# Front of a two-graph kernel: G's weights prepared and multiplied first, rows normalised by VectorE, ReLU at the transpose's eviction

## The chip, the cores and the metric

The kernel runs on one NeuronCore of a Trainium2 chip. The metric is the device time of one execution in microseconds (us), the median of three runs. TensorE (PE) multiplies, VectorE (DVE), ScalarE (ACT) and GpSimd (POOL) work on tiles of 128 partitions, SyncE (SP) and the other engines issue DMA transfers. Engines run on their own queues, in order, and meet at semaphores.

## The reference, cut to what matters

x is 3327x256, padded here to 26 row tiles of 128; adj is 3327x3327 of zeros and ones. All is float32.

```python
h = maximum(layernorm(x), 0)                    # (x - mean) / sqrt(var + 1e-5), then ReLU
# first graph block
hW    = h @ W_sa                                # "H" below, 256 columns
s_l, s_r = hW @ a_sa[:256], hW @ a_sa[256:]     # left and right sums
e     = where(adj != 0, exp(-leaky_relu(s_l[:, None] + s_r[None, :], 0.01)), 0)
x_a   = (e / (sum(e, 1) + 1e-5)) @ hW
x_b   = adj @ (h @ W_gcnb) + b_gcnb             # "G" below: h @ [W_gcnb, Wa, Wb], 258 columns
gates = sigmoid([adj @ h, h] @ Wa.T + ba), the same with Wb, bb
x     = x + sigmoid(gate_a * x_a + gate_b * x_b)
# second graph block: two attention layers over maximum(layernorm(x), 0), added to x
```

## The kernel before

Each float32 operand of a large product is split into a high part (rounded to float32r) and a low part (the rest), and `product3` (L1104) multiplies high by high, high by low and low by high, over two halves k of the 256 rows: 6 matmuls for one 128-row result.

The **front** walks over 13 pairs of row tiles, one step p per pair. For each pair: layer norm statistics on VectorE with a power on GpSimd (`statistics` L724, `variances` L732 to L736, `inverse_root` L398, `scales` L742 to L748), done ahead for groups of tiles (0-1, 2-5, 6-9, 10-17, 18-25); normalisation with ReLU on ScalarE into HN (`normalise`, L445); four transposes on TensorE (`transpose0`, L1131); ScalarE's copy of the high part out of PSUM (L453) and VectorE's subtraction of the low part (L780, "split" below) into HT; then products: left sums (`WSL`, 6 matmuls), G (12 matmuls of 258 columns), H (12 matmuls of 260 columns, which carry right sums and gate columns too). ScalarE copies the high parts out (L459 left sums, L464 G, L469 H), VectorE subtracts the low parts (L787, L793, L794).

Beside this run the **units** of the first block's attention: unit n is one pair of source tiles for one block of 256 target rows: ScalarE's Prelu (L479) and Exp (L486), VectorE's mask with adj (L801), ScalarE's high part (L493), VectorE's low part (L807), and 20 matmuls (L1173 to L1177). From step 2 on each step of the front also holds one unit on TensorE. Afterwards 156 further units follow, and then the second block with its own written-out schedule, which the change does not touch.

The order on each engine is written out by hand: one loop over p per engine. In step p, TensorE has the transposes of pair p+1, left sums and G of pair p (`products_g`), H (`products_h`), and a unit; ScalarE has the high part of pair p+1, the unit's steps, the evictions, and last the normalisation of pair p+2; VectorE has the split of pair p+1, the subtractions, mask and low part, and at the end of some steps (`LN_STATS`, `LN_CHAIN`) the statistics of later tiles. In step 0 the transposes of pair 1 stand between G and H.

Ahead of the loop, VectorE makes the weights' parts (L757 to L774): two products of W_sa with the rows of a_sa, two reductions to the vectors WV, a copy of them into the weights' spare columns and into WSL, a high part of all 1040 weight columns (L770), and the low parts of WSL (L771) and of all columns (L774). TensorE waits for the last (`w_ready`) before any product. Columns 0 to 257 of each half are G's, 258 to 519 are H's with the added columns. The transfers are issued by SP in this order: x tiles 0-1, the weights, the rows of a_sa, x tiles 2-5, 6-13, 14-25, the biases.

PSUM results of the front rotate over four banks; `projected` makes TensorE wait until the bank's earlier content was evicted.

Of the kernel before, what the change touches and what calls it, by code (L numbers as in the profile page):

```python
# [5 lines left out]
F32 = mybir.dt.float32  # L6
F32R = mybir.dt.float32r
ALU = mybir.AluOpType
# [3 lines left out]
P = 128  # L12
# [3 lines left out]
D = 256  # L16
# [72 lines left out]
def two_graph_blocks(nc, xt, adjt, wx, rows, wst, out):  # L89
    ctx = ExitStack()  # L90
    with ctx:
# [3 lines left out]
        def sem(name):  # L95
            return ctx.enter_context(nc.semaphore(name))
# [71 lines left out]
        x_in = [sem(f"x_in{i}") for i in range(len(X_PARTS))]  # L168
        w_in = sem("w_in")
        const_in = sem("const_in")  # L170
        ident0 = sem("ident0")
# [266 lines left out]
        def _(act):  # L438
            def normalise(pr):
                act.wait_ge(ln_done, next(i for i, (t0, t1) in enumerate(LN_PARTS) if 2 * pr + 1 < t1) + 1)  # L440
                if pr:
                    act.wait_ge(tp_done, pr)
                for h in range(2):
                    t = 2 * pr + h
                    last = nc.scalar.activation(HN[:, h, :], X[:, t, :], ACT.Relu, scale=RSTD[:, t:t + 1],  # L445
                                                bias=NMR[:, t:t + 1])
                last.then_inc(hn_done, 1)
# [79 lines left out]

            normalise(0)
            transposed_high(0)
            normalise(1)  # L530
            for p in range(PAIRS):
                if 1 <= p < PAIRS - 1:
                    transposed_high(p + 1)
                if p >= 1:
                    leaky0(p - 1)
                left_sums(p)
                if p >= 1:
# [183 lines left out]
        def _(dve):  # L721
# [28 lines left out]

            dve.wait_ge(x_in[0], 16)
            statistics(0, 2)
            variances(0, 0, 2, 1)
            scales(0, 0, 2)
            dve.wait_ge(w_in, 32)
            for side in range(2):
                nc.vector.tensor_tensor(PEB[:, :, 0:D] if side == 0 else PAB[:, :, 0:D],  # L757
                                        WRAW0[:, :, GX:GX + D],
                                        AROW[:, side * D:(side + 1) * D].unsqueeze(1).broadcast_to([P, K, D]),
                                        ALU.mult).then_inc(wv_step, 1)  # L760
            dve.wait_ge(wv_step, 2)
            nc.vector.reduce_sum(WV[:, 0, :], PEB[:, :, 0:D], AX).then_inc(wv_step, 1)
            nc.vector.reduce_sum(WV[:, 1, :], PAB[:, :, 0:D], AX).then_inc(wv_step, 1)
            dve.wait_ge(wv_step, 4)
            nc.vector.tensor_copy(WRAW0[:, :, GX + D + 2:GX + D + 3], WV[:, 1, :].unsqueeze(2)).then_inc(wv_step, 1)
            nc.vector.memset(WRAW0[:, :, GX + D + 3:WC], 0.0).then_inc(wv_step, 1)
            nc.vector.tensor_copy(WSL[:, 0, :, :], WV[:, 0, :].unsqueeze(2).broadcast_to([P, K, P]))\
              .then_inc(wv_step, 1)
            dve.wait_ge(wv_step, 7)
            nc.vector.tensor_copy(WX[:, 0, :, :], WRAW0).then_inc(wv_step, 1)  # L770
            nc.vector.tensor_tensor(WSL[:, 1, :, :], WV[:, 0, :].unsqueeze(2).broadcast_to([P, K, P]),  # L771
                                    WSL[:, 0, :, :].bitcast(F32), ALU.subtract).then_inc(w_ready, 1)
            dve.wait_ge(wv_step, 8)
            nc.vector.tensor_tensor(WX[:, 1, :, :], WRAW0, WX[:, 0, :, :].bitcast(F32), ALU.subtract)\  # L774
              .then_inc(w_ready, 1)


            def transposed_low(pr):
                dve.wait_ge(hthi_done, pr + 1)
                nc.vector.tensor_tensor(HT[pr % 2][:, 1, :, :],  # L780
                                        PS[:, bank_of(pr, 0), :].rearrange("p (k n) -> p k n", k=K),
                                        HT[pr % 2][:, 0, :, :].bitcast(F32), ALU.subtract).then_inc(htlo_done, 1)

# [69 lines left out]

            transposed_low(0)
            dve.wait_ge(x_in[1], 16)
            statistics(2, 6)
            variances(1, 2, 6, 2)
            scales(1, 2, 6)
            for p in range(PAIRS):
                if 1 <= p < PAIRS - 1:  # L860
                    transposed_low(p + 1)
                g_low(p, 0)
                if p >= 1:
                    mask0(p - 1)
                g_low(p, 1)
                if p == 0:
                    transposed_low(1)
                h2_low(p, 0)
                if p >= 1:
# [227 lines left out]
        def _(pe):  # L1097
# [36 lines left out]

            def products_g(pr):
                ht = HT[pr % 2]
                pe.wait_ge(htlo_done, pr + 1)
                projected(turn(pr, 1))
                product3(PS[:, bank_of(pr, 1), 0:256], lambda a, k: WSL[:, a, k, :], lambda c, k: ht[:, c, k, :])\
                    .then_inc(sl_mm, 1)  # L1140
                for h in range(2):
# [39 lines left out]
            transpose0(0)  # L1181
            pe.wait_ge(w_ready, 2)
            for p in range(PAIRS):
                if 1 <= p < PAIRS - 1:
                    transpose0(p + 1)
                products_g(p)
                if p == 0:
                    transpose0(1)
                products_h(p)
                if p == 2:  # L1190
                    pe.wait_ge(ones_set, 2)
                if p >= 2:
                    unit0(p - 2)
# [231 lines left out]
```

## Time and profile before

| | |
|---|---|
| median of 3 runs | 1650.37 us (1650.23 to 1650.54) |
| the profiled execution | 1650.44 us, its span 1648.6 us |
| TensorE matmuls | 1570.8 us busy, 95% |
| VectorE | 1184.1 us, 72% |
| ScalarE | 1086.5 us, 66% |
| GpSimd | 996.7 us, 60% |

The span is what lies between the first and the last recorded instruction. Busy shares are averages over stages with different limits. A matmul's row shows its latency, while the next may start earlier, so the rate of a stream is read from the starts. Times in the timeline are from the span's start; a group of like instructions is one row with its count, and its second number is the time that it took together.

### The profile page before, as it was taken

The numbers are of one execution on the slowest core, as the hardware profiler recorded it, in microseconds if no ns is written. First come the engines' busy times: TensorE is split into PE (matmuls) and PEld (weight loads), VectorE is DVE, ScalarE is ACT, GpSimd is POOL, SyncE is SP. The second block draws the span as 40 slices with busy tenths as digits, with TensorE's granted clock in tenths as the row PEclk, the third lists the DMA queues.
The fourth block names the chain that finished last, engine by engine and source line by source line (L and its number), as shares of the span: only waits on it lengthen the run. The fifth ranks groups of instructions, "written<-read, shape, count | busy, mean of one in ns | idle before, by whom it ended". The sixth has DMA issues, their size and how long they took to land.

```text
span 1648.6 us, 34734 instructions
## 1 busy us (share of the span) xinstructions
PE 1570.8 (95%) x12902; PEld 1544.9 (94%) x12902; DVE 1184.1 (72%) x2138; ACT 1086.5 (66%) x2115; POOL 996.7 (60%) x874
## 2 busy tenths in 40 slices
PE   5899999999999999999999999989999999999984
PEld 5899999999999999999999999979999999999984
DVE  6556766766675677777777778746777777777774
ACT  4679898989984566666666666636666666666653
POOL 1112222222210588888888888827888888888886
PEclk9999999999999999999999999999999999999998
DMA  4124444554430133333333335412333333333332
GB/s 144 39 52 116 121 118 117 135 133 117 122 85 26 56 97 97 96 96 97 97 96 97 98 96 207 136 32 81 100 97 96 101 100 97 102 97 97 97 103 71
DMA packets 88665, 163.35 MB, mean 99 GB/s; under 512 B 9265, under 2 KB 19376, under 8 KB 88240
## 3 DMA queue, kind: packets, MB, share of 16 engines
q1 hardware_dynamic: 60624, 113.41, 23.3%
q0 software_dynamic: 24336, 44.31, 11.0%
q10 hardware_dynamic: 3536, 3.41, 0.6%
q8 instruction: 102, 1.67, 0.4%
q14 instruction: 67, 0.55, 0.1%
HBM read 147.99 MB, written 13.11 MB: 98 GB/s over the span
## 4 chain that ended last, share of the span: by engine, by line
PE 74%; POOL 10%; issue 8%; DVE 3%; ACT 3%; DMA 0%; POOLq 0%; DVEq 0%; SPq 0%; ACTq 0%
PE PS L1104 26%; PE PS L1302 8%; PE PS L1305 7%; PE PS L1304 7%; POOL FR L427 5%; PE PS L1177 5%; PE PS L1174 5%; PE PS L1176 5%; PE PS L1175 5%; PE PS L1173 5%; POOL X L420 4%; DVE AF L937 1%; ACT FR L600 1%; ACT ROW L620 1%; POOL PAB L420 0%
## 5 line engine op out<-in xcount | busy, mean ns | idle before, releaser
L1104 PE MATMUL PS<-FR,RB 128*128 128x256 f32 x4056 | 541.3, 283 | 9.4 <-DVE RB L987 5.4
L427 POOL TENSOR_TENSOR FR<-AF,FR 128x512 fp32r<-128x512 f32 x338 | 449.7, 1330 | 162.9 <-ACT FR L600 162.9
L1104 PEld LDWEIGHTS PS<-FR,RB 128*128 128x128 f32 x4056 | 501.8, 189 | 18.1 <-ACT X L582 10.7
L420 POOL TENSOR_TENSOR X<-X,ROW 128x512 f32<-128x512 f32 x294 | 397.1, 1351 | 70.4 <-ACT ROW L610 70.4
L1302 PE MATMUL PS<-FR,RA 128*128 128x256 f32 x1352 | 389.0, 288 | 26.1 <-POOL FR L427 26.0
L1305 PE MATMUL PS<-FR,RA 128*128 128x256 f32 x1352 | 379.7, 281 | 0.0
L1304 PE MATMUL PS<-FR,RA 128*128 128x256 f32 x1352 | 378.9, 280 | 0.0
L1302 PEld LDWEIGHTS PS<-FR,RA 128*128 128x128 f32 x1352 | 254.3, 188 | 37.8 <-POOL FR L427 35.5
L937 DVE TENSOR_TENSOR AF<-PS,AJ 128x512 f32<-128x512 f32 x338 | 231.3, 684 | 79.5 <-ACT PS L594 78.5
L393 POOL DMA_DIRECT2D STGT<-adjt x169 | 90.3, 535 | 295.9 <-PE PS L1177 295.9
L582 ACT ACTIVATE X<-PS 128x512 f32<-128x512 f32 x271 | 161.1, 595 | 159.0 <-DVE AF L912 154.4
L600 ACT ACTIVATE FR<-AF 128x512 fp32r<-128x512 f32 x338 | 214.0, 633 | 74.1 <-DVE AF L937 72.3
L1304 PEld LDWEIGHTS PS<-FR,RA 128*128 128x128 f32 x1352 | 254.8, 188 | 0.0
L1305 PEld LDWEIGHTS PS<-FR,RA 128*128 128x128 f32 x1352 | 254.7, 188 | 0.0
L912 DVE TENSOR_TENSOR AF<-PS,AF 128x512 f32<-128x512 f32 x286 | 196.3, 687 | 74.9 <-PE PS L1104 71.9
L947 DVE TENSOR_TENSOR AF<-PS,AF 128x512 f32<-128x512 f32 x312 | 212.1, 680 | 0.0
L594 ACT ACTIVATE PS<-X 128x512 f32<-128x512 f32 x294 | 174.2, 593 | 50.9 <-POOL X L420 50.1
L1173 PE MATMUL PS<-RA,FR 128*128 128x258 f32 x676 | 192.1, 284 | 2.0 <-DVE FR L807 2.0
L1177 PE MATMUL PS<-RB,STGT 128*128 128x258 f32 x676 | 192.9, 285 | 0.0
L1174 PE MATMUL PS<-RA,FR 128*128 128x256 f32 x676 | 192.3, 284 | 0.0
L1176 PE MATMUL PS<-RB,STGT 128*128 128x258 f32 x676 | 192.2, 284 | 0.0
L1175 PE MATMUL PS<-RA,FR 128*128 128x258 f32 x676 | 191.3, 283 | 0.0
(138 smaller groups left out, 2378.0 us busy)
## 6 DMA issues: line engine op xcount, KB each, us to landing
AJ<-adjt SPq DMA_DIRECT2D x338, 256.0 KB, 2.7
STGT<-adjt POOLq DMA_DIRECT2D x169, 256.0 KB, 3.0
xt_scratch<-ROW SPq DMA_DIRECT2D x12, 512.0 KB, 2.6
RB<-xt_scratch SPq DMA_DIRECT2D x12, 512.0 KB, 4.9
x_scratch<-X ACTq DMA_DIRECT2D x13, 256.0 KB, 2.2
ROW<-x_scratch SPq DMA_DIRECT2D x13, 256.0 KB, 3.3
out<-ROW SPq DMA_DIRECT2D x12, 256.0 KB, 3.3
X<-xt SPq DMA_DIRECT2D x1, 1536.0 KB, 11.4
```

The source lines that it names most:

```text
L420: nc.gpsimd.tensor_tensor(slot, slot, MB.unsqueeze(1).broadcast_to([P, 2, 256]), ALU.subtract)\
L427: nc.gpsimd.tensor_tensor(LO[g % 2], WA[g % 2], HI[g % 3].bitcast(F32), ALU.subtract)\
L937: nc.vector.tensor_tensor(WA[g % 2], PS[:, 2 + g % 2, :], ADJ[g % NADJ], ALU.mult).then_inc(mask_d, 1)
L1104: last = nc.tensor.matmul(out, stationary(a, k), moving(b, k), start=(k == 0 and i == 0), stop=(k == K - 1 and i == 2))
L1173: nc.tensor.matmul(e_to[:, 0:GX], e_hi, RA[:, j, 0:GX], start=first, stop=False)
L1174: nc.tensor.matmul(e_to[:, 0:D], e_hi, RA[:, j, GX:GX + D], start=False, stop=False)
L1175: nc.tensor.matmul(e_to[:, 0:GX], e_lo, RA[:, j, 0:GX], start=False, stop=final)
L1176: nc.tensor.matmul(a_to[:, 0:GX], adj, G[:, j, 0:GX], start=first, stop=False)
L1177: last = nc.tensor.matmul(a_to[:, 0:GX], adj, G[:, j, GX:2 * GX], start=False, stop=final)
L1302: nc.tensor.matmul(to, w_hi_, hi, start=(u == 0 and h == 0 and d == 0), stop=False, skip_group_check=True)
L1304: nc.tensor.matmul(to, w_hi_, lo, start=False, stop=False, skip_group_check=True)
L1305: last = nc.tensor.matmul(to, w_lo_, hi, start=False, stop=final, skip_group_check=True)
```

## The change

VectorE takes over the normalisation (as multiply and add, without ReLU); the ReLU is applied where the transposed pair leaves PSUM, by ScalarE for the high part and by a maximum within VectorE's split. G's weight columns are split first: their high part by ScalarE as its first instruction, the low part by VectorE. The preparation of the other weights moves behind the normalisation of pair 0, the statistics of tiles 2 to 5, the split of pair 0 and the normalisation of pair 1. TensorE does G of pair 0 first, then the transposes of pair 1, and then the left sums and H. In later steps VectorE normalises pair p+2 right behind the split of pair p+1; left sums stand ahead of G as before.

```diff
 sp:
-            sp.dma_start(AROW, rows[:, 0:2 * D]).then_inc(w_in, 16)
+            sp.dma_start(AROW, rows[:, 0:2 * D]).then_inc(row_in, 16)
 scalar:
-            def normalise(pr):   # Relu activation, scale=RSTD, bias=NMR
...
-                                     PS[:, bank_of(pr, 0), :].rearrange("p (k n) -> p k n", k=K), ACT.Copy)\
+                                     PS[:, bank_of(pr, 0), :].rearrange("p (k n) -> p k n", k=K), ACT.Relu)\
...
-            normalise(0)
+            act.wait_ge(w_in, 16)
+            nc.scalar.activation(WX[:, 0, :, 0:GX], WRAW0[:, :, 0:GX], ACT.Copy).then_inc(wg_hi, 1)
             transposed_high(0)
-            normalise(1)
             for p in range(PAIRS):
...
-                left_sums(p)
                 if p >= 1:
+                    left_sums(p)
                     exp0(p - 1)
                 g_high(p, 0)
                 g_high(p, 1)
                 if p == 0:
                     transposed_high(1)
+                    left_sums(0)
...
-                if p + 2 < PAIRS:
-                    normalise(p + 2)
 vector:
+            def normalise(pr):
+                dve.wait_ge(ln_done, next(i for i, (t0, t1) in enumerate(LN_PARTS) if 2 * pr + 1 < t1) + 1)
+                if pr:
+                    dve.wait_ge(tp_done, pr)
+                for h in range(2):
+                    t = 2 * pr + h
+                    last = nc.vector.tensor_scalar(HN[:, h, :], X[:, t, :], RSTD[:, t:t + 1], NMR[:, t:t + 1],
+                                                   ALU.mult, ALU.add)
+                last.then_inc(hn_done, 1)
             def transposed_low(pr):
-                nc.vector.tensor_tensor(HT low, PS, HT high, ALU.subtract)
+                nc.vector.scalar_tensor_tensor(HT low, PS, 0.0, HT high, ALU.max, ALU.subtract)
...
+            dve.wait_ge(x_in[0], 16)
+            statistics(0, 2)
+            variances(0, 0, 2, 1)
+            scales(0, 0, 2)
+            normalise(0)
+            dve.wait_ge(wg_hi, 1)
+            nc.vector.tensor_tensor(WX[:, 1, :, 0:GX], WRAW0[:, :, 0:GX], WX[:, 0, :, 0:GX].bitcast(F32),
+                                    ALU.subtract).then_inc(wg_ready, 1)
+            dve.wait_ge(x_in[1], 16)
+            statistics(2, 6)
+            variances(1, 2, 6, 2)
+            transposed_low(0)
+            dve.wait_ge(row_in, 16)
+            # the two products of W_sa with a_sa
+            scales(1, 2, 6)
+            normalise(1)
+            # reductions, WSL, and the high and low parts of columns GX:WC only -> w_ready
             for p in range(PAIRS):
                 if 1 <= p < PAIRS - 1:
                     transposed_low(p + 1)
+                if 1 <= p < PAIRS - 2:
+                    normalise(p + 2)
...
                 if p == 0:
                     transposed_low(1)
+                    normalise(2)
 tensor:
-            pe.wait_ge(w_ready, 2)
+            pe.wait_ge(wg_ready, 1)
             for p in range(PAIRS):
                 if 1 <= p < PAIRS - 1:
                     transpose0(p + 1)
+                pe.wait_ge(htlo_done, p + 1)
+                if p >= 1:
+                    products_l(p)               # left sums, taken out of products_g
                 products_g(p)
                 if p == 0:
                     transpose0(1)
+                    pe.wait_ge(w_ready, 2)
+                    products_l(0)
                 products_h(p)
```

## Rows read from the trace of the kernel before

**Rows 1.** Busy time by stretch: stretch, length, engines' busy (instructions touching it), clock, DMA.
```profile
28.00:28.50 0.50, 0.50 (x4) 0.50 (x4) 0.43 (x3) 0.50 (x2) 0.00 (x0) 1.00 0.00 0
29.50:30.00 0.50, 0.50 (x7) 0.50 (x6) 0.50 (x2) 0.08 (x1) 0.00 (x0) 1.00 0.00 0
44.00:52.00 8.00, 7.10 (x46) 7.10 (x47) 5.25 (x16) 3.26 (x8) 0.00 (x0) 0.79 0.00 1
80.00:100.00 20.00, 20.00 (x170) 19.99 (x169) 10.64 (x27) 15.32 (x39) 1.59 (x3) 1.00 0.20 49
112.00:116.00 4.00, 2.04 (x13) 1.86 (x12) 2.59 (x4) 4.00 (x10) 0.53 (x1) 0.82 0.44 113
```

**Rows 2.** DMA issues, 0 to 40 us: median us to landing is last.
```profile
X<-xt SPq DMA_DIRECT2D x1, 1024.0 KB, 8.2
AJ<-wx SPq DMA_DIRECT2D x1, 516.0 KB, 4.2
X<-xt SPq DMA_DIRECT2D x1, 512.0 KB, 6.2
```

**Rows 3.** Timeline, 1 to 14 us: start, duration, engine, line; idle before and its releaser.
```profile
1.22 0.64 SPq L297 DMA_DIRECT2D AJ<-wx  x1
...
2.53 1.74 SPq L300 DMA_DIRECT2D X<-xt  x3
...
6.67 1.09 ACT L445 ACTIVATE AF<-X,LNT 128x256 f32<-128x256 f32 x2 [4.64 <-DVE LNT L748]
...
8.80 0.69 DVE L762 TENSOR_REDUCE COL<-PEB 128x2 f32<-128x512 f32 x1
...
10.20 0.28 DVE L767 CAST FR<-COL 128x256 fp32r<-128x256 f32 x1
...
10.52 0.70 DVE L770 CAST WX<-AJ 128x1040 fp32r<-128x1040 f32 x1
...
11.47 1.23 DVE L774 TENSOR_TENSOR WX<-AJ,WX 128x1040 fp32r<-128x1040 f32 x1
...
13.22 1.40 DVE L724 BATCH_NORM_STATS2 ROW<-X 128x6 f32<-128x256 f32 x4
...
13.45 1.62 PE L1104 MATMUL PS<-FR 128*128 128x256 f32 x6 [4.46 <-DVE FR L780]
```

**Rows 4.** Timeline, 14 to 30 us.
```profile
14.87 2.78 PE L1104 MATMUL PS<-WX,FR 128*128 128x258 f32 x12
...
15.32 1.02 POOL L398 TENSOR_TENSOR LNT<-LNT,COL 128x4 f32<-128x4 f32 x1 [9.54 <-DVE LNT L735]
...
17.23 1.09 ACT L445 ACTIVATE AF<-X,LNT 128x256 f32<-128x256 f32 x2 [7.61 <-DVE LNT L748]
...
20.91 2.97 PE L1104 MATMUL PS<-WX,FR 128*128 128x260 f32 x12 [1.41 <-DVE FR L780]
...
24.19 1.08 ACT L445 ACTIVATE AF<-X,LNT 128x256 f32<-128x256 f32 x2
...
24.73 1.40 DVE L724 BATCH_NORM_STATS2 ROW<-X 128x6 f32<-128x256 f32 x4
...
28.64 0.68 DVE L780 TENSOR_TENSOR FR<-PS,FR 128x512 fp32r<-128x512 f32 x1
...
29.81 0.68 DVE L801 TENSOR_TENSOR AF<-AF,STGT 128x512 f32<-128x512 f32 x1
```

**Rows 5.** Timeline, 34 to 45 us.
```profile
34.19 0.67 DVE L780 TENSOR_TENSOR FR<-PS,FR 128x512 fp32r<-128x512 f32 x1
...
36.31 0.68 DVE L801 TENSOR_TENSOR AF<-AF,STGT 128x512 f32<-128x512 f32 x1
...
44.90 1.89 PE L1104 MATMUL PS<-WX,FR 128*128 128x260 f32 x12 [2.88 <-DVE FR L780]
```

**Rows 6.** Groups by line with their shapes, whole span: count, busy us, mean ns.
```profile
L837 DVE SCALAR_TENSOR_TENSOR PEB<-PS,COL,PAB 128x256 f32<-128x256 f32 x26 | 11.3, 478 | 0.2 <-ACT PAB L504 0.2
...
L787 DVE TENSOR_TENSOR RB<-PS,RB 128x258 fp32r<-128x258 f32 x26 | 10.9, 423 | 13.0 <-ACT RB L464 12.8
```

More of the change, by code:

```diff
@@ L169, in two_graph_blocks @@
         w_in = sem("w_in")
+        row_in = sem("row_in")
+        wg_hi = sem("wg_hi")
+        wg_ready = sem("wg_ready")
         const_in = sem("const_in")
@@ L438, in _ @@
         def _(act):
-            def normalise(pr):
[L440 to L447, printed above, removed]
             def transposed_high(pr):
@@ L535, in _ @@
                     leaky0(p - 1)
-                left_sums(p)
-                if p >= 1:
+                    left_sums(p)
                     exp0(p - 1)
@@ L749, in scales @@
                   .then_inc(ln_done, 1)
[L751 to L775, printed above, removed]
+            def normalise(pr):
[7 more added lines that the diff above has]
+                last.then_inc(hn_done, 1)
@@ L778, in transposed_low @@
             def transposed_low(pr):
                 dve.wait_ge(hthi_done, pr + 1)
-                nc.vector.tensor_tensor(HT[pr % 2][:, 1, :, :],
-                                        PS[:, bank_of(pr, 0), :].rearrange("p (k n) -> p k n", k=K),
-                                        HT[pr % 2][:, 0, :, :].bitcast(F32), ALU.subtract).then_inc(htlo_done, 1)
+                nc.vector.scalar_tensor_tensor(HT[pr % 2][:, 1, :, :],
+                                               PS[:, bank_of(pr, 0), :].rearrange("p (k n) -> p k n", k=K), 0.0,
+                                               HT[pr % 2][:, 0, :, :].bitcast(F32), ALU.max, ALU.subtract)\
+                  .then_inc(htlo_done, 1)
@@ L857, in _ @@
             variances(1, 2, 6, 2)
-            scales(1, 2, 6)
+            transposed_low(0)
+            dve.wait_ge(row_in, 16)
+            for side in range(2):
+                nc.vector.tensor_tensor(PEB[:, :, 0:D] if side == 0 else PAB[:, :, 0:D],
+                                        WRAW0[:, :, GX:GX + D],
+                                        AROW[:, side * D:(side + 1) * D].unsqueeze(1).broadcast_to([P, K, D]),
+                                        ALU.mult).then_inc(wv_step, 1)
+            scales(1, 2, 6)
+            normalise(1)
+            dve.wait_ge(wv_step, 2)
+            nc.vector.reduce_sum(WV[:, 0, :], PEB[:, :, 0:D], AX).then_inc(wv_step, 1)
+            nc.vector.reduce_sum(WV[:, 1, :], PAB[:, :, 0:D], AX).then_inc(wv_step, 1)
+            dve.wait_ge(wv_step, 4)
+            nc.vector.tensor_copy(WRAW0[:, :, GX + D + 2:GX + D + 3], WV[:, 1, :].unsqueeze(2)).then_inc(wv_step, 1)
+            nc.vector.memset(WRAW0[:, :, GX + D + 3:WC], 0.0).then_inc(wv_step, 1)
+            nc.vector.tensor_copy(WSL[:, 0, :, :], WV[:, 0, :].unsqueeze(2).broadcast_to([P, K, P]))\
+              .then_inc(wv_step, 1)
+            dve.wait_ge(wv_step, 7)
+            nc.vector.tensor_copy(WX[:, 0, :, GX:WC], WRAW0[:, :, GX:WC]).then_inc(wv_step, 1)
+            nc.vector.tensor_tensor(WSL[:, 1, :, :], WV[:, 0, :].unsqueeze(2).broadcast_to([P, K, P]),
+                                    WSL[:, 0, :, :].bitcast(F32), ALU.subtract).then_inc(w_ready, 1)
+            dve.wait_ge(wv_step, 8)
+            nc.vector.tensor_tensor(WX[:, 1, :, GX:WC], WRAW0[:, :, GX:WC], WX[:, 0, :, GX:WC].bitcast(F32),
+                                    ALU.subtract).then_inc(w_ready, 1)
             for p in range(PAIRS):
@@ L1140, in products_g @@
                     .then_inc(sl_mm, 1)
+            def products_g(pr):
+                ht = HT[pr % 2]
                 for h in range(2):
```

4 lines of the change are left out of this document (1 added, 3 removed).

## The prediction

> **What bounds the kernel now.** I first read the busy times over 20 us stretches: from 80 to 100 us TensorE is busy 20.00 of 20.00 us, VectorE 10.64 and ScalarE 15.32 [rows 1]. There the front loop (one pair of row tiles per step, 6.5 us each) runs at TensorE's speed, and whatever comes earlier on TensorE's queue comes earlier at the end as well. The change touches the stretch ahead of this, so I followed the chain of waits through 0 to 45 us and then the timeline of the same stretch. The reader is to see three things in it. (1) Until 13.45 us TensorE does nothing but four transposes: it waits for VectorE, which has prepared all weights in one piece, ending with the 1.23 us subtraction at 11.47, and only then splits the first transposed pair [rows 3]. (2) From there to 34 us the chain runs through waits on the small engines: the second chain of row statistics ends at 17.2, the second normalisation on ScalarE follows it, the products for H start at 20.91, the third normalisation starts on ScalarE only at 24.19, and the step's split of the next pair on VectorE only at 28.64 [rows 4]. (3) At 42 to 44.9 us TensorE stands still again for 2.88 us, since a statistics chain lies on VectorE's queue ahead of the split for which TensorE waits until 44.90 [rows 5]. From 44.90 on TensorE is the bound, apart from a shorter wait of the same kind near 66 us and a pause after 112 us [rows 1], both far behind the change.
>
> The sum is made against the profiled execution: 1650.44 us with a span of 1648.6, so 1.84 us lie outside the span and are left alone. The median of the runs is 1650.37, 0.07 less, so a difference in span carries over to the median as it is.
>
> **The change part by part.** *Arrival of data.* The second x transfer (512 KB) is issued as the first of the three at 2.53 and lands 6.2 us later, at 8.73; the weights land 4.2 us after 1.22, at 5.4 [rows 2, 3]. The queue of SP is unchanged. Before, VectorE read these rows of x at 13.22, so the landing was hidden; now VectorE waits for it.
>
> *ScalarE's new copy of G's weights* (2x258 elements) costs 0.60 us like its other 512-wide copies. It runs 5.4 to 6.0, while ScalarE waits for nothing else until 6.67 [rows 3], so it costs nothing; with that cover gone it would cost its 0.60.
>
> *Normalisation on VectorE* has no row of its own. The nearest row below is the 128x256 cast from SBUF, 0.28 us (about 0.21 from start to start), the nearest above the 128x258 tensor_tensor, 0.42 us (0.34 from start to start) [rows 3, 6]. A per-partition operand adds about 0.05: the scalar_tensor_tensor with one takes 0.478 where the plain form takes 0.423 [rows 6]. I take 0.33 us, 0.25 from start to start, since the 128x1040 cast at 0.70 us against 1.23 for the subtraction of that shape [rows 3] shows that one-source operations from SBUF are the cheaper kind. A pair then holds VectorE for 0.50, with ends 0.42 and 0.75; ScalarE paid 1.08 [rows 4].
>
> The Trainium skill ("VectorE: DVE Perf Modes", "The perf-mode tier table") states that fp32 tensor_scalar and copies out of SBUF handle two elements per cycle and tensor_tensor one. The two rows of 1040 elements agree; a tensor_scalar of this width is in no row. By it the pair costs what I take; if it were to fail, the sum below would be 2.2 instead of 3.0 us.
>
> *ReLU in the transposes' eviction:* ScalarE's copy becomes a ReLU of equal shape, and VectorE's split becomes a scalar_tensor_tensor with a constant: 0.68 each as before, at most 0.05 more (row above) on the four splits that lie on the path. I take nothing, upper end 0.2.
>
> *New order on VectorE, step by step.* First statistics until 6.64 as before. Normalise(0) 6.67 to 7.2; transposes from 7.3 to 8.4; ScalarE's eviction until 9.0. VectorE subtracts G's weights (0.69) until 7.9 and waits for x until 8.75. Statistics of four tiles: the POOL power came 2.10 after their start (13.22 to 15.32) and takes 1.02 [rows 3, 4], so it runs 10.85 to 11.87. Meanwhile the split of pair 0 runs at 10.76 to 11.44, and the products for G start at about 11.55, where TensorE before began at 13.45. VectorE's two weight products (2 x 0.61) lead to 11.97+0.61 = 12.58, the four small scaling steps take 0.79 (the power ended at 16.34, ScalarE began at 17.23, less 0.10 for the handoff to VectorE), normalise(1) runs 13.38 to 13.88. Then the old weight chain: from 8.80 to 10.52 it took 1.72 up to the cast, so the cast stands at 15.60; it now has 524 elements instead of 1040, 0.42 by interpolation between 0.28 and 0.70; the last subtraction is about 0.70 instead of 1.23. It ends at 16.97. TensorE, which finished G's products at 14.3 and the transposes of pair 1 at 15.3, waits for this until 17.05.
>
> Left sums take 1.42 to the next product (13.45 to 14.87), so the products for H start at 18.47 against 20.91: 2.44 ahead. Their 2.97 us end at 21.44. Two new waits lie beside this and cost nothing: H's second product needs the left sums evicted (18.7+0.4, needed at 19.9), and its first needs the split of pair 1 (18.2).
>
> *The step after.* Statistics(6,10) start 0.86 after H's end, at 22.30 (24.73 before); the split of pair 2 comes 3.91 later, 26.21 (28.64 before, 2.43 ahead). Then normalise(3) now sits between this split and the mask: mask 0 at 27.64, 29.81 before: 2.17 ahead. This carries over to the next split, 34.19-2.17 = 32.02. Before, the stretch from 34.19 to the next mask at 36.31 took 2.12, because ScalarE's normalise (1.08) had delayed the transposes and the products; now those are done in time, and the mask comes 0.60+0.50+0.33 = 1.43 after the split: 33.45, or 2.86 ahead. Statistics, power, split and TensorE's start behind it follow the mask as they did: 42.04 against 44.90.
>
> *TensorE's clock.* Later, matmuls of 256 to 260 columns start every 0.12 us (170 in 20 us) [rows 1]; G's 12 took 2.78 us, 0.22 each after the last one's tail [rows 4]. The first rate is that of 2.4 GHz, the second that of 1.2. Four matmuls touch the half microsecond at 28.0 and seven that at 29.5 [rows 1], so the rate rose near 29, some 3.7 us after the stream had begun anew behind the normalisation that ended at 25.27 [rows 4]; the granted clock reads 1.00 in both. With the new order the stream is unbroken from 17.05, so I expect the fast rate near 21, which takes about 0.15 off H's end. Sum: 2.86+0.15 = **3.0 us**. From 42 us on nothing absorbs it; normalise sits in VectorE's wait of over 1 us for G's evictions, and ScalarE only gains.
>
> **Forecast:** 1650.37-3.0 = 1647.4 us.
>
> **Rivals.** *A, the forecast's mechanism*, own range 1646.9 to 1648.4: plus 3 x 0.25 for three pairs of normalise on the path at the upper price and 0.2 for the splits, minus 0.5 where TensorE is fast sooner. *B, a slow spell of the clock goes or comes.* After the pause before 44.90 the granted clock was 0.79 over 44 to 52 us, which is 8 x 0.21 = 1.7 us lost in a spell at half rate; over 112 to 116 it was 0.82 with TensorE busy half of it [rows 1]. The pause stays 2.6 us long, so I expect the spell; if it falls out, 1645.7. If instead the unchanged shorter wait near 66 us, which had none, gets one, 1649.1. A new pause of 2 us ahead of 26.2 may bring a spell too, which costs under 0.3 there since VectorE leads.
>
> The Trainium skill ("TensorE: Matmul & The Clock Gate", "What's actually happening") says that the watch on TensorE's activity runs freely and does not start anew with the kernel, so that equal kernels differ in their number of slow matmuls. By it either sign of B is open by luck of position; the three runs within 0.31 us of each other speak against much luck here.
>
> *C, the transfer binds.* If x's second part lands later than 8.73, all that follows moves one for one; were it as late as the third part, issued about 3.1 and landing 8.2 later at 11.3 [rows 2], 2.6 of the 3.0 us are gone: 1650.0. Against it: the landing is measured, under the same issue order. *D, the change doesn't shorten:* the lead is lost before TensorE becomes the bound, if the stop at 42 us hung on something fixed in time; the x transfers are through long before that and nothing else is so fixed, so little speaks for it: 1650.4. *E, slower:* TensorE does not reach the fast rate in the broken stream. Place: 21 to 46 us. Price: products of 0.22 instead of 0.12 us. Step 1's H, begun at 26.9, ends at 29.8; four transposes take about 0.9, step 2's 30 products 6.7, unit 0's 20 products 4.3, transposes 0.9 and step 3's first 18 products 4.0, so that step 3's H begins at 46.6 and not at 44.90: +1.7, so 1652.1. It decides once TensorE is still slow at 31 us. Against it: the unbroken stretch from 17.05 to about 24 is longer than any before it.
>
> **Numbers.** A 0.56; B without the spell 0.14, with another 0.09; C 0.07; D 0.05; E 0.04; 0.05 for what isn't listed, half on either side. 0.2% is 3.3 us, about what a measurement of this kernel tells from no change; it lies at 1647.07, within A's own range. Faster by over that: 0.25 of A's 0.56, all of B's 0.14, and 0.03, 0.42. Slower by over 0.2%, above 1653.7, is half of E (slow beyond 46 us) and half the unlisted: 0.05. Within: 0.53. The range 1645.2 to 1650.2 takes in A, both B and C.
>
> **What would show it.** The scalar and vector rows at 5.4 (weights' copy), a statistics row starting at 8.7 (C if later), normalise rows of 0.28 to 0.42, TensorE's first product at 11.55, H's products at 18.5, the split of pair 3 at 32.0, the mask at 33.4 and TensorE's restart at 41.9; then the same order shifted by 3 us, granted clock below 1 once near 43 to 48 and once near 110 to 115. The forecast is wrong if TensorE's restart stands within 1 us of 44.9, or if the restart is early and the end isn't.

## The result, and the profile after

The changed kernel takes 1645.90 us, the median of 18 runs (1643.61 to 1649.0), against 1649.25 us for the kernel before in 18 runs of its own (1647.38 to 1650.54). The ratio is 0.9979 with a 95% interval of 0.9973 to 0.9986, which is 3.5 us less (2.3 to 4.5). Forecast were 1647.4 us, 3.0 less than the 1650.37 of before's first three runs; before's median over 18 runs lies 1.1 lower than that, so the differences are compared and not the times. Single runs of one kernel lie up to 5 us apart, much more than the first three runs of before showed, so most of what follows is read from starts in the profiles. These too differ, by up to 0.6 us between profiles of one kernel (below, "Both kernels once more"), and a smaller difference is not told by one pair of profiles.

The profiled execution took 1646.19 us with a span of 1644.4, 4.2 less than before's 1648.6. Its page, part 1 (busy us, share of the span, count):

```profile
PE 1568.1 (95%) x12902; PEld 1542.5 (94%) x12902; DVE 1191.8 (72%) x2165; ACT 1074.2 (65%) x2090; POOL 998.1 (61%) x874
```

VectorE has gained 7.7 us of work and ScalarE lost 12.3; TensorE has the same 12902 matmuls. The timeline of the changed kernel (start, duration, engine, line; in brackets the idle time before and what ended it) answers to [rows 3 to 5]:

```profile
5.50 0.63 ACT L522 ACTIVATE WX<-AJ 128x516 fp32r<-128x516 f32 x1 [3.46 <-DMA AJ<-wx]
...
8.80 1.41 DVE L715 BATCH_NORM_STATS2 ROW<-X 128x6 f32<-128x256 f32 x4 [0.89 <-DMA X<-xt]
...
11.63 2.92 PE L1113 MATMUL PS<-WX,FR 128*128 128x258 f32 x12 [3.10 <-DVE FR L755]
...
17.19 1.04 PE L1113 MATMUL PS<-FR 128*128 128x256 f32 x6 [2.14 <-DVE WX L863]
...
18.46 2.97 PE L1113 MATMUL PS<-WX,FR 128*128 128x260 f32 x12 [0.23 <-DVE FR L755]
...
26.20 0.68 DVE L755 SCALAR_TENSOR_TENSOR FR<-PS,FR 128x512 fp32r<-128x512 f32 x1
26.80 0.72 DVE L749 TENSOR_SCALAR AF<-X,LNT 128x256 f32<-128x256 f32 x2
26.94 1.98 PE L1113 MATMUL PS<-WX,FR 128*128 128x260 f32 x12 [2.89 <-DVE FR L755]
27.44 0.42 DVE L763 TENSOR_TENSOR RB<-PS,RB 128x258 fp32r<-128x258 f32 x1
27.78 0.68 DVE L777 TENSOR_TENSOR AF<-AF,STGT 128x512 f32<-128x512 f32 x1
...
33.72 0.68 DVE L777 TENSOR_TENSOR AF<-AF,STGT 128x512 f32<-128x512 f32 x1
...
42.31 2.97 PE L1113 MATMUL PS<-WX,FR 128*128 128x260 f32 x12 [2.70 <-DVE FR L755]
...
64.67 1.72 PE L1113 MATMUL PS<-WX,FR 128*128 128x260 f32 x12 [1.46 <-DVE FR L755]
...
111.36 0.36 PE L1184 MATMUL PS<-RA,FR 128*128 128x258 f32 x1 [1.96 <-DVE FR L783]
```

In the kernel before, H of step 5 and unit 12 stand at:

```profile
67.44 1.73 PE L1104 MATMUL PS<-WX,FR 128*128 128x260 f32 x12 [1.44 <-DVE FR L780]
...
114.21 0.36 PE L1173 MATMUL PS<-RA,FR 128*128 128x258 f32 x1 [1.96 <-DVE FR L807]
```

Called the restart below is TensorE's start on H of step 3, behind its pause. The reader is to see that the lead is there from the start and grows a little: H of step 0 starts at 18.46 instead of 20.91 [rows 4], the restart at 42.31 instead of 44.90 [rows 5], H of step 5 at 64.67 instead of 67.44. Three pauses of over 1 us remain between H of step 0 and H of step 5, each ended by VectorE's split (L755): 2.89, 2.70 and 1.46 us. Unit 12 starts at 111.36 against 114.21, so 2.85 us of lead enter the long part of the kernel. The second block's first weight products start at 1084.45 against 1088.62, 4.17 ahead, and from there the spans run alike. The missing 1.3 us is TensorE's clock. A spell below is a stretch of the front in which the granted clock is near 0.5, that is 1.2 GHz. The changed kernel by stretch (length, busy us and instructions of PE, PEld, DVE, ACT, POOL, then granted clock):

```profile
18.00:22.00 4.00, 3.77 (x21) 3.54 (x20) 1.66 (x7) 1.21 (x4) 0.00 (x0) 0.58 0.22 70
28.00:32.00 4.00, 4.00 (x23) 4.00 (x22) 3.37 (x11) 3.09 (x8) 0.00 (x0) 0.57 0.02 4
42.00:46.00 4.00, 3.69 (x19) 3.69 (x20) 3.37 (x11) 1.29 (x3) 0.00 (x0) 0.59 0.00 0
112.00:116.00 4.00, 4.00 (x36) 4.00 (x35) 2.91 (x5) 4.00 (x10) 0.53 (x1) 1.00 0.13 20
```

Behind the pause at 109 to 111 us the clock stayed at 2.4 GHz, where the kernel before fell to 1.2 GHz (0.82 over 112 to 116, [rows 1]). On the other side the changed kernel has a slow spell at 18 to 22 and one at 28 to 32 which before didn't have.

### The profile page after: what moved, and what is told of

The parts are those of the page before. It is cut to its first block, busy times and chain, and to the rows that moved or that the text cites. A ratio compares the mean times of both kernels' runs of the same rounds, so it can differ in the third digit from the quotient of the medians.

```text
span 1644.4 us, 34736 instructions
## 1 busy us (share of the span) xinstructions
PE 1568.1 (95%) x12902; PEld 1542.5 (94%) x12902; DVE 1191.8 (72%) x2165; ACT 1074.2 (65%) x2090; POOL 998.1 (61%) x874
## 4 chain that ended last, share of the span: by engine, by line
PE 73%; POOL 11%; issue 8%; DVE 4%; ACT 3%; DMA 0%; POOLq 0%; SPq 0%; DVEq 0%; ACTq 0%
PE PS L1113 25%; PE PS L1318 7%; PE PS L1321 7%; PE PS L1320 7%; POOL FR L430 5%; PE PS L1188 5%; PE PS L1185 5%; PE PS L1187 5%; PE PS L1186 5%; PE PS L1184 5%; POOL X L423 5%; DVE AF L946 1%; ACT FR L591 1%; ACT ROW L611 1%; POOL PAB L423 0%
## 5 line engine op out<-in xcount | busy, mean ns | idle before, releaser
L1113 PEld LDWEIGHTS PS<-FR,RB 128*128 128x128 f32 x4056 | 501.9, 189 | 18.2 <-ACT X L573 10.9
```

The source lines that it names most:

```text
L1113: last = nc.tensor.matmul(out, stationary(a, k), moving(b, k), start=(k == 0 and i == 0), stop=(k == K - 1 and i == 2))
```

## The experiments

I hold that the lead comes from the order on VectorE's queue ahead of H of step 0 and that the remaining pauses are that queue as well. The rivals are that ScalarE's freedom is what counts, and that the clock makes the difference. Unless another is named, kernels are edits of the changed one; "before" in a ratio is the kernel before, run on the same chip.

**The new order alone.** ScalarE keeps the normalisation with the ReLU, at the places of the kernel before; VectorE's order is the changed one.

```diff
-            normalise(0); normalise(1); normalise(2); normalise(p + 2)   # VectorE
+            normalise(0)          # ScalarE, behind the copy of G's weights
             transposed_high(0)
+            normalise(1)
...
                 h2_high(p, 1)
+                if p + 2 < PAIRS:
+                    normalise(p + 2)
```

> The new order alone (G's weights first, the other weights behind), with ScalarE still normalising with the ReLU, as before. Theory (the lead comes from VectorE's weight chain standing later and shorter): H's first product near 18.0 us, the mask of unit 0 near 26.6, TensorE's restart behind the third statistics chain near 41.7, which is 3.2 us ahead of before's 44.90 and even 0.6 ahead of the changed kernel's 42.31, since VectorE is spared three pairs of 0.65 us; time 1646 us or less. Rival (both halves are needed, since ScalarE's normalise holds up the transposes): restart at 43.5 or later, time about 1648.

1645.61 us, ratio 0.9986 (0.9978 to 0.9995). The timeline:

```profile
26.02 0.68 DVE L779 TENSOR_TENSOR AF<-AF,STGT 128x512 f32<-128x512 f32 x1
...
30.40 0.67 DVE L758 TENSOR_TENSOR FR<-PS,FR 128x512 fp32r<-128x512 f32 x1
...
32.53 0.68 DVE L779 TENSOR_TENSOR AF<-AF,STGT 128x512 f32<-128x512 f32 x1
...
41.12 2.97 PE L1110 MATMUL PS<-WX,FR 128*128 128x260 f32 x12 [2.87 <-DVE FR L758]
...
64.76 1.73 PE L1110 MATMUL PS<-WX,FR 128*128 128x260 f32 x12 [1.43 <-DVE FR L758]
```

The restart is 3.78 us ahead of before, 1.2 more than in the first profile of the whole change and 0.6 to 1.2 more than in its four profiles. So the theory holds, and more strongly than expected: with the new order in place, moving the normalisation to VectorE costs about 1 us at this point. It does not show at the end of this profile, since in it the clock was at 1.2 GHz through nearly all of 40 to 47 us, and by 64.76 the extra lead was gone:

```profile
40.00:47.00 7.00, 5.88 (x27) 5.88 (x28) 5.16 (x16) 2.49 (x5) 0.00 (x0) 0.52 0.00 1
```

The two ratios, 0.9986 and 0.9979, have overlapping intervals; which of the two kernels is faster these runs do not tell. That the order alone gives a gain they do show.

**The normalisation alone.** The kernel before with `normalise` on VectorE and the ReLU at the eviction; the weights' order is unchanged.

```diff
-                                     PS[:, bank_of(pr, 0), :]..., ACT.Copy)   # ScalarE's high part
+                                     PS[:, bank_of(pr, 0), :]..., ACT.Relu)
...
                     transposed_low(p + 1)
+                if 1 <= p < PAIRS - 2:
+                    normalise(p + 2)      # VectorE
```

> The normalisation on VectorE and the ReLU at the eviction alone, with the order of the weights as before. Theory: TensorE's first product stays at 13.45 us, H starts near 20.5, the mask of unit 0 stays near 29.8, the restart comes near 44.4, 0.5 us ahead of before; time 1649 us, not to be told from before. Rival (freeing ScalarE is half of the gain or more): restart at 43.5 or earlier, time 1647.5 or less.

1647.89 us, ratio 0.9998 (0.9989 to 1.0007): no change that can be told, as the theory said. At the restart the theory missed by 1 us: 43.35, 1.55 ahead and not 0.5, which is what the rival said (43.5 or earlier). Against before's second profile, with its restart at 44.45, it is 1.1 ahead.

```profile
19.88 2.60 PE L1107 MATMUL PS<-WX,FR 128*128 128x260 f32 x12 [1.41 <-DVE FR L778]
...
43.35 2.27 PE L1107 MATMUL PS<-WX,FR 128*128 128x260 f32 x12 [2.72 <-DVE FR L778]
```

H of step 0 is 1.0 ahead at 19.88 (0.4 ahead of before's second profile), and the transposes no longer wait for ScalarE. The halves give 3.78 and 1.55, together 5.3 where the whole gives 2.6. That both shorten the same stretch, and that what VectorE carries for the one lies on the path of the other, fits these numbers; beyond them it is argued. Of the 1.5 us that still stand at 65.90, none is seen in the median; in the profile, 1.8 us are lost behind 1100 us, where the clock was at 0.57 to 0.91 between 1596 and 1608, a place that the edit does not touch. Whether that happens in most runs stays open.

**Scaling steps behind the split.** The four small steps that wait for GpSimd's power go behind the next split of a transposed pair.

```diff
                     transposed_low(p + 1)
+                if p - 1 in LN_CHAIN:
+                    scales(LN_CHAIN[p - 1], *LN_PARTS[LN_CHAIN[p - 1]])
                 if 1 <= p < PAIRS - 2:
                     normalise(p + 2)
...
-                    scales(i, *LN_PARTS[i])
```

> The changed kernel, with the four small scaling steps of a statistics chain (which wait for GpSimd's power) moved on VectorE's queue behind the next split of a transposed pair. Theory (TensorE's pauses before 26.94, 42.31 and 64.67 us are VectorE's queue order, nothing else): the pauses of 2.9, 2.7 and 1.5 us shrink to under 1 each, and the time falls by 3 to 5 us below the changed kernel, to about 1642. Rival (TensorE is bound by ScalarE's and VectorE's work per step, so the pause only moves): less than 1.5 us of gain.

1641.14 us, ratio 0.9962 (0.9950 to 0.9975). How much less than the changed kernel this is depends on the measure: the medians are 4.8 us apart and the spans of the profiles 5.1, the two ratios to before only 2.8, with intervals that just touch (0.9973 to 0.9975). All five runs (1640.51 to 1641.84) lie below the fastest of the changed kernel's 18 (1643.61). Two starts of H and that of unit 12:

```profile
24.35 1.71 PE L1114 MATMUL PS<-WX,FR 128*128 128x260 f32 x12 [1.02 <-DVE FR L755]
...
38.63 1.72 PE L1114 MATMUL PS<-WX,FR 128*128 128x260 f32 x12 [0.18 <-DVE FR L755]
...
106.21 0.36 PE L1185 MATMUL PS<-RA,FR 128*128 128x258 f32 x1 [1.96 <-DVE FR L783]
```

The pauses of 2.89 and 2.70 are 1.02 and 0.18, and none is left near 64. The restart comes 3.7 us earlier and unit 12 5.2 us; 0.34 of each can be put to x, which landed earlier in this profile (the statistics start at 8.46 instead of 8.80). The granted clock is 1.00 over the whole of 20 to 120 us:

```profile
20.00:120.00 100.00, 93.78 (x764) 91.76 (x763) 71.41 (x212) 66.16 (x164) 13.36 (x20) 1.00 0.17 43
```

Nothing else was touched, so the pauses were VectorE's queue: the split had its operands (in the changed kernel ScalarE's half for the split at 26.20 had ended at 22.54) and stood behind steps that waited for GpSimd. What the spells that are gone add to the gain, this run does not separate.

**Matmuls in the pauses.** 59 matmuls that nobody reads keep TensorE busy where it paused. They write into the PSUM bank of the running sum of adj times G, beside it, and the kernel's result is then not the reference's; all other work is as in the changed kernel.

```diff
+            def filler(n):
+                for i in range(n):
+                    nc.tensor.matmul(PS[:, 3, 260:512], WX[:, 0, 0, 0:P], WX[:, 0, 0, 0:252], start=True, stop=True,
+                                     skip_group_check=True)
...
                 products_g(p)
+                filler({1: 18, 3: 18, 5: 9}.get(p, 0))
...
+                filler(14 if n == UNITS - 1 else 0)
                 unit0(n)
```

> The changed kernel, with extra matmuls of 252 columns that nobody reads, into unused columns of a PSUM bank, where TensorE pauses in the front: 18 before H of step 1, 18 before H of step 3, 9 before H of step 5, 14 before unit 12. Theory (the difference between the two profiles beyond 2.6 to 2.8 us, and the spread of single runs, are spells at 1.2 GHz that follow the pauses): no granted clock below 1 between 22 and 120 us, starts behind the pauses unchanged within 0.3 us, median 1 to 1.5 us below the changed kernel, spread of the runs narrower. Rival (the clock has nothing to do with it): median unchanged or later.

1644.50 us in 11 runs (1643.23 to 1644.88), ratio 0.9977 (0.9968 to 0.9986). The median is 1.4 below the changed kernel's, as expected, and so is the profile's span with 1643.1 (1.3 below); the ratio is only 0.0002 below the changed kernel's 0.9979, so by that measure no gain can be told. The runs span 1.65 us, where the changed kernel's span 5.4 and the 11 runs of the new order alone, measured beside these, 5.4 as well. The profile from 22 to 120 us, and the restart with unit 12:

```profile
22.00:120.00 98.00, 94.79 (x781) 93.36 (x780) 67.85 (x202) 61.73 (x153) 12.68 (x19) 1.00 0.17 41
```
```profile
41.77 1.73 PE L1113 MATMUL PS<-WX,FR 128*128 128x260 f32 x12 [0.62 <-DVE FR L755]
...
109.51 0.36 PE L1189 MATMUL PS<-RA,FR 128*128 128x258 f32 x1 [0.33 <-DVE FR L783]
```

With no pause there is no slow spell. The restart is 0.54 earlier than in the changed kernel's profile, more than the 0.3 expected; here H of step 0 ran partly at the fast rate (12 products in 2.25 us). From the restart to unit 12 it takes 67.74 us where the changed kernel takes 69.05, so the clock is worth about 1.3 us there. It is also what spreads the runs of the changed kernel: the 8 of 18 whose mean granted clock was 0.994 or 0.995 took 1643.61 to 1644.68 us, the 10 at 0.991 to 0.993 took 1645.88 to 1649.0.

**One more tensor_scalar per pair.** Its result goes to a scratch tile.

```diff
+                    if h == 0:
+                        nc.vector.tensor_scalar(SCR[:, :], X[:, t, :], RSTD[:, t:t + 1], NMR[:, t:t + 1],
+                                                ALU.mult, ALU.add)
                     last = nc.vector.tensor_scalar(HN[:, h, :], ...
```

> The changed kernel with one more tensor_scalar per pair of row tiles (same input, written to a scratch tile that nobody reads), 0.33 us of VectorE each. Theory (three pairs, 1, 3 and 4, lie on the path to TensorE's restart of step 3, the others beside it): H of step 1 0.6 to 0.7 later (27.6), the restart 1.0 later (43.3), starts from 64 us on 1.0 later and no more although seven further pairs follow. Rival (VectorE is not on the path): restart within 0.3 of 42.31. Rival (VectorE binds every step): 3 us or more at the end of the front.

1647.06 us, ratio 0.9992 (0.9983 to 1.0001).

```profile
42.76 2.92 PE L1117 MATMUL PS<-WX,FR 128*128 128x260 f32 x12 [3.04 <-DVE FR L759]
...
65.31 1.72 PE L1117 MATMUL PS<-WX,FR 128*128 128x260 f32 x12 [1.46 <-DVE FR L759]
```

The restart is 0.45 later than in the changed kernel's first profile, H of step 5 and unit 12 (112.00) 0.64, not 1.0. Counted from the start of the statistics of tiles 2 to 5 (8.58 here), which takes out when x landed, the restart is 0.7 to 0.9 later than in the four profiles of the changed front, near the 1.0 of three pairs; how many of them show these profiles cannot tell. H of step 1 did not move (26.75 against 26.94), as here H of step 0 took 2.67 us instead of 2.97. From step 5 on nothing is added by the later pairs, as the theory had it, and both rivals are out.

**Late scaling steps, with x tiles 2 to 5 first.** On top of the late scaling steps:

```diff
             sp.dma_start(X[:, 0:2, :], xt[:, 0:2, :]).then_inc(x_in[0], 16)
+            sp.dma_start(X[:, 2:6, :], xt[:, 2:6, :]).then_inc(x_in[1], 16)
             sp.dma_start(WRAW0[:, :, 0:GX + D + 2], wx).then_inc(w_in, 16)
...
-            # subtraction of G's low weights, ahead of statistics(2, 6)
+            # the same, behind variances(1, 2, 6, 2)
```

> The kernel with late scaling steps, and in addition x tiles 2 to 5 transferred ahead of the weights, their statistics ahead of the subtraction of G's low weights on VectorE. Theory (the queue of VectorE from the landing of that transfer at 8.7 us on sets everything behind): the four statistics start near 7.2 instead of 8.5 to 8.8, normalise(1) near 12.5 instead of 13.05 to 13.39, H near 17.5, all later starts 0.7 to 0.9 earlier, time near 1640.3. Rival (the weights now land too late, and their high part on ScalarE holds up the rest): G's first product later than 11.5 us and no gain.

1641.94 us, ratio 0.9954 (0.9939 to 0.9968), not to be told from 0.9962 without the move.

```profile
17.61 2.97 PE L1115 MATMUL PS<-WX,FR 128*128 128x260 f32 x12 [0.29 <-DVE FR L756]
...
38.46 1.73 PE L1115 MATMUL PS<-WX,FR 128*128 128x260 f32 x12 [0.20 <-DVE FR L756]
```

The rival did not come: G's first product stands at 10.74. The theory's 17.5 for H did, 0.7 earlier than the 18.30 of the kernel with late scaling alone, but only 0.17 of it is left at 38.46: H ran at 1.2 GHz (2.97 us for 12), where without the move it took 2.46. The transfer is on the path up to H of step 0, and in this profile the clock took its gain.

**Late scaling steps, ScalarE normalising.**

> New order and late scaling steps, but with ScalarE normalising. Theory (with the pauses gone, ScalarE's normalise of 1.08 stands just ahead of the transposes, VectorE's pair of 0.65 just ahead of the mask, and the two prices nearly cancel): start of H in step 3 within 0.6 us of the 38.63 with VectorE's normalise, time within 1 us of 1641.1. Rival (moving the normalisation is what the gain rests on once the pauses are gone): 1.5 us or more slower.

1639.85 us in 4 runs, ratio 0.9949 (0.9935 to 0.9963), the lowest of all.

```profile
37.08 1.73 PE L1111 MATMUL PS<-WX,FR 128*128 128x260 f32 x12 [0.34 <-DVE FR L758]
...
104.69 0.36 PE L1182 MATMUL PS<-RA,FR 128*128 128x258 f32 x1 [2.05 <-DVE FR L785]
```

Step 3's H is 1.55 ahead of the version with VectorE's normalise, where within 0.6 was expected, and unit 12 1.52. So in the profiles the normalisation is better placed on ScalarE also without the pauses, once the order is the new one. In time the two are 1.3 us apart, with intervals that overlap, so that this is the faster kernel is likely and not shown.

**The same with x tiles 2 to 5 first.**

> New order, ScalarE normalising, late scaling steps, and x tiles 2 to 5 transferred first with their statistics ahead of G's low weights. Theory (ScalarE's normalise costs nothing net, the earlier transfer gives 0.5 to 0.8 us up to H of step 0 but most of that is lost again where ScalarE's normalise comes last on its queue): H of step 0 near 17.1, H of step 3 within 0.5 us of 37.08, time near 1639.7, not to be told from the kernel without the transfer's move. Rival (the landing of x binds): H of step 3 near 36.3, time near 1639.

1641.47 us, ratio 0.9955 (0.9941 to 0.9969).

```profile
9.87 1.09 PE L1139 MATMUL PS<-IDN,AF 128*128 128x128 f32 x4 [9.87 <-ACT AF L449]
...
37.83 1.72 PE L1112 MATMUL PS<-WX,FR 128*128 128x260 f32 x12 [0.34 <-DVE FR L759]
```

Both expectations missed: the first transposes start at 9.87 instead of 8.11, H of step 0 at 18.51 and not 17.1, and H of step 3 is 0.75 later. ScalarE's first instruction is the copy of G's weights, which now land later (it starts at 8.11 instead of 6.35), and normalise(0) stands behind it on ScalarE's queue.

**The price of a per-partition operand.** Twenty operations at the end of VectorE's program, otherwise the changed kernel:

```diff
+                    lambda: nc.vector.tensor_scalar(dst, src, RSTD[:, 0:1], NMR[:, 0:1], ALU.mult, ALU.add),
+                    lambda: nc.vector.tensor_scalar(dst, src, 1.5, 0.5, ALU.mult, ALU.add),
+                    lambda: nc.vector.tensor_scalar(dst, src, RSTD[:, 0:1], None, ALU.mult),
+                    lambda: nc.vector.tensor_copy(dst, src),
+                    lambda: nc.vector.tensor_tensor(dst, src, src, ALU.add),
```

> The changed kernel with 20 operations more at the very end of VectorE's program, each 128x256 fp32 from and to SBUF, one waiting for the other: tensor_scalar with two per-partition operands, with two constants, with one per-partition operand, a copy, and a tensor_tensor, four times each. Theory (a per-partition operand keeps an operation at one element per cycle): 0.40 us with per-partition operands, 0.28 with constants and for the copy, 0.42 for tensor_tensor. Rival (the 0.40 of normalise comes from the tiles' places or from neighbours): 0.28 with per-partition operands as well.

Groups by line with their shapes (count | busy us, mean ns of one):

```profile
L1113 DVE TENSOR_TENSOR BIAS<-AF 128x256 f32<-128x256 f32 x4 | 1.7, 424 | 0.1
L1109 DVE TENSOR_SCALAR BIAS<-AF,LNT 128x256 f32<-128x256 f32 x4 | 1.6, 409 | 0.1
L1111 DVE TENSOR_SCALAR BIAS<-AF,LNT 128x256 f32<-128x256 f32 x4 | 1.4, 352 | 0.1
L1110 DVE TENSOR_SCALAR BIAS<-AF 128x256 f32<-128x256 f32 x4 | 1.2, 294 | 0.1
```

Two operands take 409 ns, one 352, none 294 (and the copy the same 294): steps of 57 and 58, so the theory that such an operand bars the faster form has the wrong shape, and the rival's 0.28 with such operands did not come either. The width decides it:

> The same twenty operations at the end of VectorE's program, 512 wide. At 256 wide they took 0.409 us with two per-partition operands, 0.352 with one, 0.294 with constants and as a copy, 0.424 as tensor_tensor. Theory (each per-partition operand is a fixed 0.058 on top of two elements per cycle): 0.427+0.115 = 0.54 with two, 0.49 with one, 0.43 with constants. Rival (the operand slows each element): 0.66 or more with two.

```profile
L1113 DVE TENSOR_TENSOR AF<-AF 128x512 f32<-128x512 f32 x3 | 2.1, 692 | 0.1
L1111 DVE TENSOR_SCALAR AF<-AF,LNT 128x512 f32<-128x512 f32 x3 | 1.5, 485 | 0.1
L1112 DVE COPY AF<-AF 128x512 f32<-128x512 f32 x3 | 1.3, 427 | 0.1
L1109 DVE TENSOR_SCALAR AF<-AF,LNT 128x512 f32<-128x512 f32 x2 | 1.1, 546 | 0.1
L1110 DVE TENSOR_SCALAR AF<-AF 128x512 f32<-128x512 f32 x2 | 0.9, 427 | 0.1
```

At twice the width the steps are 58 and 61 ns, and 256 elements more cost 133 to 137 ns in every one-source form, 268 in tensor_tensor. The price is fixed per operand, and the form stays the fast one.

**Both kernels once more.**

> The changed kernel once more, for a second profile. Theory (spells at 1.2 GHz stand where pauses and the chip's own rhythm happen to meet): up to 64 us every start stands within 0.5 us of the first profile, but at least one spell stands elsewhere or is missing. Rival (spells are fixed by the program): the same spells at the same places within 0.3 us.

> The kernel before once more, for a second profile. Theory: H of step 0 at 20.9 and the restart of step 3 at 44.9 within 0.5 us, the spells at 46 and 114 us partly elsewhere or missing, the span different by what these spells cost, 1.3 to 1.7 us each. Rival: the same spells, the same span within 0.3 us.

The changed kernel's second profile has its restart at 42.13 and the same slow stretches (0.57 over 28 to 32, 0.59 over 42 to 46, 1.00 over 112 to 116), span 1644.1: the rival's case. Before's second has the spells at 46 and 114 us again, span 1648.2, and this restart:

```profile
44.45 1.75 PE L1104 MATMUL PS<-WX,FR 128*128 128x260 f32 x12 [2.87 <-DVE FR L780]
```

Its H of step 0 stands at 20.29, 0.62 before the first profile's and so outside the 0.5 expected. But the kernel with the twenty operations is the changed kernel up to its last microseconds, and it gave a third profile of that front, with another pattern and a span of 1646.9:

```profile
42.06 2.97 PE L1129 MATMUL PS<-WX,FR 128*128 128x260 f32 x12 [2.73 <-DVE FR L756]
...
65.77 1.72 PE L1129 MATMUL PS<-WX,FR 128*128 128x260 f32 x12 [1.46 <-DVE FR L756]
```
```profile
41.00:49.00 8.00, 6.94 (x35) 6.94 (x36) 5.66 (x18) 1.29 (x3) 0.00 (x0) 0.57 0.00 0
113.00:117.00 4.00, 4.00 (x23) 4.00 (x22) 2.91 (x5) 3.80 (x9) 0.08 (x1) 0.57 0.08 23
```

The restart is in place, H of step 5 is 1.1 us later behind a spell of about twice the length (from the restart to unit 12 it takes 70.41 us), and there is a second spell at 113. The kernel with the 512-wide operations is a fourth profile of that front: restart at 41.76, clock 1.00 over 28 to 32 and over 112 to 116, 0.57 over 42 to 46. So spells are often, but not always, in the same places for one program. Over the four profiles the statistics of tiles 2 to 5, which wait for x, start at 8.80, 8.61, 8.67 and 8.46 and the restart stands at 42.31, 42.13, 42.06 and 41.76: most of what these starts differ by is when x landed. The rule of the Trainium skill that the forecast cited ("TensorE: Matmul & The Clock Gate", "What's actually happening"), that the watch runs freely and equal kernels differ in it, agrees with this third profile and with the 5.4 us between the changed kernel's runs; two equal profiles alone would not have shown it.

## Why the prediction held, and where it did not

*Arrival of data and G first.* The weights' copy ran at 5.50 (forecast 5.4), the statistics started at 8.80 (8.75), G at 11.63 (11.55). The landing at 8.73, read off the DMA row [rows 2], was the right start of the sum, and the transfer was on the path, as the run with x moved first shows, which took 0.7 us off H. Rival C, a later landing, did not come.

*VectorE's queue up to H.* The cast stood at 15.76 (15.60) with 0.43 us (0.42), TensorE began at 17.19 (17.05), H at 18.46 (18.47), its end at 21.43 (21.44). That H agrees to 0.01 is partly luck. The forecast took it to follow the left sums, 1.42 behind 17.05, and the wait for the split of pair 1 (18.2) to cost nothing. In the run the left sums were done early, and H waited 0.23 us for that split, which ran until 18.41; at the slow rate the left sums, 1.42 behind 17.19, would have put H at 18.61.

*The step after.* Split of pair 2 at 26.20 (26.21), mask 0 at 27.78 (27.64), mask 1 at 33.72 (33.45), restart at 42.31 (42.04 before the clock's term).

*The term that was mis-sized: the normalise pair.* The forecast took 0.33 us for one and 0.50 for the pair; measured were 0.407 and 0.64 (26.80 to 27.44). It read the price of one per-partition operand off the scalar_tensor_tensor row [rows 6], but the instruction has two: 0.294+2x0.058 = 0.41. Three pairs cost 0.4 us more than forecast, within the ends that were kept. The forecast weighed the rule of the Trainium skill ("VectorE: DVE Perf Modes", "The perf-mode tier table") as if it made the pair cost 0.50. The constant-operand rows at two widths agree with the rule (256 elements more cost 133 ns, against 268 for tensor_tensor); it is the operands, not the rate, that made up the difference.

*The clock's term was wrong.* The fast rate was expected near 21 us and worth 0.15. It was there at 17.19 already (six left sums in 1.04 us instead of 1.62), and then the clock fell to 0.58 over 18 to 22, so H took its full 2.97: the term is 0. Without it and with the dearer pairs the lead at the restart was 2.6 and not 3.0. The forecast also said that a spell behind a new pause near 26 us would cost under 0.3 there: the one over 28 to 32 cost nothing that can be told, as from H of step 1 (26.94) to the restart it takes 15.37 us with it and 15.39 in the fourth profile, which has none.

*Rival B came in part.* The spell at 42 us stayed, as forecast, but the one at 114 fell out, of which the forecast said only that it would be there ("once near 110 to 115"). That is 1.3 us, and brings the profiled difference to 4.2; the medians, over many runs, differ by 3.35. So the forecast's 3.0 came with a restart lead of 2.6 and a piece from the clock on top that it had not added: the mechanism held, but that the total fell so near is in part luck. That the clock matters is shown by the filler run. Why it spared this place in three of four profiles of the changed front is open. The forecast also argued from three runs within 0.31 us that luck played little part; 18 runs spread over 3.2 us say otherwise.

*What the forecast never asked.* It counted ScalarE's freedom as a gain of 0.7 between the split at 34.19 and the mask at 36.31 [rows 5]. The gain is there: from split to mask 1.57 us instead of 2.13 with ScalarE's normalise. But the same move puts 0.77 us ahead of TensorE's start on the left sums (17.19 against 16.42) and a pair of 0.64 ahead of mask 0, which comes 1.76 later than with the order alone. Summed up, the move costs 1.2 us at the restart in these two profiles, 0.6 to 1.2 over all four. The net of the whole change was forecast well while half of it works against the other.

Rivals D and E did not come. The restart led and nothing absorbed it before 112 us, and TensorE was at 2.4 GHz between its spells.

## What to carry to other kernels

On a queue that is worked in order, an instruction that waits for another engine delays the ready one behind it: look at each pause of the bound engine, ask whether the releasing instruction itself was ready earlier, and move what waits behind it. Here that gave 4.8 us by the medians and 2.8 by the ratios, about as much again as the change under study. Cost each half of a change by itself, as a half that brings a start forward alone can cost beside the other. And where the clock of TensorE falls behind pauses, compare starts in several profiles, and take many runs before a difference of a few microseconds is believed.

## What was not expected of the hardware

A per-partition operand costs 57 to 61 ns on VectorE at either width (256 or 512), and the form stays the one that takes 0.52 to 0.54 ns per element: tensor_scalar from SBUF in fp32 took 294, 352 and 409 ns at 256 elements with none, one and two. Pauses of 1.96 to 2.9 us were in many profiles followed, or already accompanied, by a stretch at 1.2 GHz; behind the restart it cost about 1.3 us. With the late scaling steps, where no pause was longer than about 1 us between 20 and 104 us, there was none there. A pause is no sure sign: with late scaling and ScalarE normalising, TensorE paused 2.33 us before 27.49 and the clock stayed at 1.00, and with the normalisation alone it fell to 0.59 over 20 to 22 us behind pauses of 0.54 and 1.41. And TensorE's granted clock reads 1.00 where G's products of the kernel before run at the rate of 1.2 GHz (12 in 2.78 us from 14.87 on, [rows 4]), so in the first microseconds the rate must be read from the starts:

```profile
14.00:16.00 2.00, 2.00 (x12) 2.00 (x11) 1.24 (x8) 0.00 (x0) 0.68 (x1) 1.00 0.09 32
```
